# Experts' up and gate products in three passes on split weights and tokens, with activations in rings of three

**Profiler page.** The page is one execution under the profiler, slowest core; times in us unless marked ns, Lnnn a source line. Parts: engine busy times, 40 slices in busy tenths (PEclk is TensorE's granted clock), DMA queues, the critical chain, the costliest instruction groups (busy, mean ns, idle before and its releaser), DMA issues. The chain is left out here.

```text
span 656.9 us, 10356 instructions; the slowest of 8 cores (642.1 to 656.9 us)
## 1 busy us (share of the span) xinstructions
PE 565.4 (86%) x3872; PEld 442.3 (67%) x3872; DVE 351.1 (53%) x820; ACT 260.8 (40%) x433; POOL 248.1 (38%) x213
## 2 busy tenths in 40 slices
PE   4999958985989899678999996699989999987757
PEld 2667757874677556356587774476888879976634
DVE  5746536342374053254686653434688856789022
ACT  3557844221343221022376682337423562322111
POOL 1764552430340050020457674206345453455400
PEclk9999989999899999997799998789999999998779
DMA  7645028900990059831510100700331000000041
GB/s 199 153 136 140 2 97 303 299 2 1 285 298 34 1 180 307 221 83 40 172 42 17 34 17 1 277 0 1 129 126 63 1 0 1 1 1 0 1 159 66
DMA packets 31296, 63.92 MB, mean 97 GB/s; under 512 B 3008, under 2 KB 20856, under 8 KB 30608
## 3 DMA queue, kind: packets, MB, share of 16 engines
q1 hardware_dynamic: 29616, 60.20, 29.6%
q10 hardware_dynamic: 1632, 3.07, 1.4%
HBM read 56.99 MB, written 6.28 MB: 96 GB/s over the span
## 5 line engine op out<-in xcount | busy, mean ns | idle before, releaser
L590 PEld LDWEIGHTS xh_t<-tables,xh_soft 128*125 128x125 f32 x384 | 52.6, 210 | 16.8 <-issue 13.4
L590 PE MATMUL xh_t<-tables,xh_soft 128*125 128x128 f32 x384 | 61.0, 308 | 3.1 <-ACT xh_probsT L886 1.7
L886 ACT ACTIVATE xh_probsT<-xh_t 125x448 f32<-125x448 f32 x88 | 44.0, 544 | 27.3 <-PE xh_t L590 27.3
L877 ACT ACTIVATE xh_soft<-xh_soft,xh_neg_max 128x1500 f32<-128x1500 f32 x32 | 49.3, 1542 | 1.0 <-DVE xh_neg_max L696 1.0
L1214 PE MATMUL xg_o<-xgp_soft,xg_values 125*128 125x224 f32 x192 | 40.7, 372 | 4.9 <-DVE xg_attended L1376 4.9
L1214 PEld LDWEIGHTS xg_o<-xgp_soft,xg_values 125*128 125x128 f32 x192 | 38.1, 202 | 6.1 <-ACT xgp_soft L1436 4.8
L1488 POOL TENSOR_TENSOR xgp_added<-xgp_soft 125x672 f32<-125x672 f32 x16 | 25.8, 1627 | 38.9 <-ACT xgp_soft L1436 38.7
L1427 ACT ACTIVATE xg_values<-xg_s 125x512 f32<-125x512 f32 x24 | 14.4, 599 | 57.7 <-PE xg_s L1175 57.7
L690 DVE CUSTOM_DVE_ANT_0 xh_soft<-xh_s,xh_causal 128x500 f32<-128x500 f32 x48 | 31.2, 677 | 11.4 <-PE xh_s L579 10.6
L1337 DVE SCALAR_TENSOR_TENSOR xgp_soft<-xg_s,xg_rstd,xg_maskT 125x224 f32<-125x224 f32 x96 | 35.6, 444 | 3.0 <-PE xg_s L1190 3.0
L2718 PE MATMUL f1b_u<-f1e_wup,f_tokT 128*128 128x512 f32 (+1 forms) x68 | 31.4, 587 | 6.3 <-DMA f1e_wdown<-f_down 5.3
(11 more groups left out here) (488 smaller groups left out, 1506.9 us busy)
## 6 DMA issues: line engine op xcount, KB each, us to landing
f1e_wup<-f_up SPq DMA_DIRECT2D x16, 512.0 KB, 10.4
f_wq<-L_ffn_Wq SPq DMA_DIRECT2D x1, 4096.0 KB, 16.5
f1a_wo<-L_ffn_Wo SPq DMA_DIRECT2D x4, 1024.0 KB, 10.1
f1e_wdown<-f_down SPq DMA_DIRECT2D x16, 256.0 KB, 12.1
kept_rows<-ctx SPq DMA_DIRECT2D x2, 1500.0 KB
ctx_parts<-kept_high SPq DMA_DIRECT2D x4, 750.0 KB, 24.2
ctx_parts<-kept_low SPq DMA_DIRECT2D x4, 750.0 KB, 25.7
xh_raw<-ctxT SPq DMA_DIRECT2D x3, 750.0 KB, 7.7
```

What stands on the lines that cost most here:

```text
L590: mm = pe.transpose(bank[0:KC, i * 128:(i + 1) * 128], soft[m % KEYS][:, n * KC:(n + 1) * KC], ident)
L877: a.activation(soft[m % KEYS][:, :], soft[m % KEYS][:, :], ACT.Exp, bias=neg_max[:, m:m + 1], accum_out=sums[:, m:m + 1]).then_inc(s["exp_ ...
L886: a.activation(probsT[m % PROBS][:, 4 * q:4 * q + 4, :, :], by_query(bank), ACT.Copy).then_inc(copied, 1)
```

**Timings so far.**

| what | value |
|---|---|
| times of three runs | 658.82, 670.32, 682.0 us (median 670.32) |
| profiled execution | 658.69 us, span of its slowest core 656.9 us |
| 32-expert stage in it | first up product at 231.27 us, last result at 285.72 + 0.48 us |
| 8-expert stage in it | up products from 637.1 to 649.2 us |

**Task.**

```python
def _L1_ffn_ref(hidden_states, ...):           # the stage that the change acts on
    ...                                        # attention over each sequence gives x2; tokens = rmsnorm(x2)
    # router: 8 of 32 experts for each token, weights w[token, e]
    y = silu(h @ Wsg) * (h @ Wsu) @ Wsd        # the shared expert
    for e in range(32):                        # 256 -> 2 x 128 -> 256
        y = y + w[:, e] * ((silu(h @ Wg[e]) * (h @ Wu[e])) @ Wd[e])
    ...
x = x + tanh(g_xattn[i]) * Li_xattn(layernorm(x), ctx_2048)   # i = 0..3, in turn with
x = x + tanh(g_ffn[i]) * Li_ffn(layernorm(x))                 # the four feed-forward parts
```

**Change tried.** Where `ints` is given (the 32-expert stage), the up and gate products of job 2 on use weights and tokens split into a high and a low part in float32r: three passes, high by high, high by low, low by high. ScalarE makes the high parts by copies, VectorE the low part of the first half of each job's weights and of the tokens, GpSimd that of the second half; the parts stand in rings of three jobs. The first three jobs are split ahead of job 0 in ScalarE's and VectorE's order. `silu` and `act` become rings of LAG = 3 buffers, and TensorE's order is up(n), turn(n-2), down(n-3). GpSimd quantises in four pieces, behind jobs 9, 11, 13 and 15. The 8-expert stage keeps LAG = 2 and its float32 products.

```diff
--- before.py
+++ after.py
@@ -2539,10 +2539,10 @@
         v.wait_ge(s["v"], 2)
         v.reciprocal(self.inv[:, :], self.scale[:, :]).then_inc(s["inv"], 1)
 
-    def quantise(self, g):
+    def quantise(self, g, blocks):
         s = self.st.sem
         g.wait_ge(s["inv"], 1)
-        for i in range(4):
+        for i in blocks:
             row = self.rows[:, i, :]
             g.tensor_scalar(row, row, self.inv[:, i:i + 1], ROUND, ALU.mult, ALU.add).then_inc(s["p"], 1)
             g.wait_ge(s["p"], 2 * i + 1)
@@ -2675,18 +2675,23 @@
 
 
 
-    LAG = 2
+    WHOLE, PARTS = 2, 3
+    split = ints is not None
+    LAG = 3 if split else 2
     jobs, RING = weights.jobs, weights.ring
     with ExitStack() as ctx:
-        st = Stage(nc, ctx, name, "v routed silu_done acted sum_done added "
+        st = Stage(nc, ctx, name, "v routed silu_done acted sum_done added tok_high tok_low up_high up_low0 up_low1 "
                    + bank_sems("u", 3) + " " + bank_sems("t", 2))
         s, routed = st.sem, router.weights
         ub, tb = Banks(st, "u", 3), Banks(st, "t", 2)
         total = st.ps("total", [128, 512])
         ident = core.consts[:, C_IDENT:C_IDENT + 128]
         wup, wdown = weights.wup, weights.wdown
-        silu = [st.sb(f"silu{i}", [128, 2, INNER_E]) for i in range(2)]
-        act = [st.sb(f"act{i}", [128, 2, INNER_E]) for i in range(2)]
+        silu = [st.sb(f"silu{i}", [128, 2, INNER_E]) for i in range(LAG)]
+        act = [st.sb(f"act{i}", [128, 2, INNER_E]) for i in range(LAG)]
+        if split:
+            tok_high, tok_low = (st.sb(f"tok_{n}", [128, 2, 128], F32R) for n in ("high", "low"))
+            up_high, up_low = ([st.sb(f"up_{n}{i}", [128, 2, 2, 2 * INNER_E], F32R) for i in range(PARTS)] for n in ("high", "low"))
         actT = [st.sb(f"actT{i}", [128, 2, 128]) for i in range(2)]
         summed = st.sb("summed", [128, D])
         ub.number(*range(len(jobs)))
@@ -2714,6 +2719,18 @@
                     size = len(jobs[n])
                     weights.arrived(pe, n)
                     bank, filled = ub.take(pe, n)
+                    if split and n >= WHOLE:
+                        m = n - WHOLE
+                        pe.wait_ge(s["tok_low"], 1)
+                        pe.wait_ge(s["up_high"], m + 1)
+                        pairs = [(k, pair) for k in range(2) for pair in split_parts(
+                            tok_high[:, k, :], tok_low[:, k, :], up_high[m % PARTS][:, :, k, :], up_low[m % PARTS][:, :, k, :])]
+                        for i, (k, (lhsT, rhs)) in enumerate(pairs):
+                            if i == 1 or i == 4:
+                                pe.wait_ge(s[f"up_low{k}"], m + 1)
+                            mm = pe.matmul(bank[:, :].rearrange("p (e n) -> p e n", e=2), lhsT, rhs, start=(i == 0), stop=(i == len(pairs) - 1))
+                        mm.then_inc(filled, 1)
+                        return
                     for k in range(2):
                         mm = pe.matmul(bank[:, 0:size * 2 * INNER_E].rearrange("p (e n) -> p e n", e=size), tokT[:, k, :],
                                        wup[n % RING][:, 0:size, k, :], start=(k == 0), stop=(k == 1))
@@ -2723,7 +2740,7 @@
                     pe.wait_ge(s["acted"], n + 1)
                     bank, filled = tb.take(pe, n)
                     for i in range(len(jobs[n])):
-                        mm = pe.transpose(bank[:, i * 128:(i + 1) * 128], act[n % 2][:, i, :], ident)
+                        mm = pe.transpose(bank[:, i * 128:(i + 1) * 128], act[n % LAG][:, i, :], ident)
                     mm.then_inc(filled, 1)
 
                 def down(n):
@@ -2736,13 +2753,20 @@
                 for n in range(len(jobs) + LAG):
                     if n < len(jobs):
                         up(n)
-                    if 0 <= n - 1 < len(jobs):
-                        turn(n - 1)
+                    if 0 <= n - LAG + 1 < len(jobs):
+                        turn(n - LAG + 1)
                     if n >= LAG:
                         down(n - LAG)
 
             @block.vector
             def _(v):
+                def low(n):
+                    if split and n < len(jobs):
+                        m = n - WHOLE
+                        v.wait_ge(s["up_high"], m + 1)
+                        v.tensor_tensor(up_low[m % PARTS][:, :, 0, :], wup[n % RING][:, :, 0, :], whole(up_high[m % PARTS][:, :, 0, :]),
+                                        ALU.subtract).then_inc(s["up_low0"], 1)
+
                 def turned(n):
                     size = len(jobs[n])
                     bank, copied = tb.get(v, n)
@@ -2753,27 +2777,35 @@
 
                 router.vector(v, s, Tally())
                 v.wait_ge(s["routed"], 1)
+                if split:
+                    v.wait_ge(s["tok_high"], 1)
+                    v.tensor_tensor(tok_low[:, :, :], tokT[:, :, :], whole(tok_high[:, :, :]), ALU.subtract).then_inc(s["tok_low"], 1)
+                    for n in range(WHOLE, WHOLE + PARTS):
+                        low(n)
                 for n, job in enumerate(jobs):
                     v.wait_ge(s["silu_done"], n + 1)
                     bank, copied = ub.get(v, n)
-                    if n >= 2:
-                        tb.filled(v, n - 2)
+                    if n >= LAG:
+                        tb.filled(v, n - LAG)
                     for i, e in enumerate(job):
                         last = i == len(job) - 1
                         ups = bank[:, (2 * i + 1) * INNER_E:(2 * i + 2) * INNER_E]
                         if e == count:
-                            mm = v.tensor_tensor(act[n % 2][:, i, :], ups, silu[n % 2][:, i, :], ALU.mult)
+                            mm = v.tensor_tensor(act[n % LAG][:, i, :], ups, silu[n % LAG][:, i, :], ALU.mult)
                         else:
-                            mm = v.scalar_tensor_tensor(out=act[n % 2][:, i, :], in0=ups, scalar=routed[:, e:e + 1],
-                                                        in1=silu[n % 2][:, i, :], op0=ALU.mult, op1=ALU.mult)
+                            mm = v.scalar_tensor_tensor(out=act[n % LAG][:, i, :], in0=ups, scalar=routed[:, e:e + 1],
+                                                        in1=silu[n % LAG][:, i, :], op0=ALU.mult, op1=ALU.mult)
                     mm.then_inc(copied, 1)
                     ub.copied(v, n)
                     v.sem_inc(s["acted"], 1)
-                    if n:
-                        turned(n - 1)
+                    if n >= LAG - 1:
+                        turned(n - LAG + 1)
+                    if n >= WHOLE:
+                        low(n + PARTS)
                     if ints is not None and n == 1:
                         ints.find_scales(v)
-                turned(len(jobs) - 1)
+                for n in range(len(jobs) - LAG + 1, len(jobs)):
+                    turned(n)
                 v.wait_ge(s["sum_done"], len(jobs))
                 source = total[:, 0:D]
                 if residual is not None:
@@ -2785,24 +2817,43 @@
 
             @block.scalar
             def _(a):
+                def high(n):
+                    if split and n < len(jobs):
+                        weights.arrived(a, n)
+                        a.activation(up_high[(n - WHOLE) % PARTS][:, :, :, :], wup[n % RING][:, :, :, :], ACT.Copy).then_inc(s["up_high"], 1)
+
+                if split:
+                    a.activation(tok_high[:, :, :], tokT[:, :, :], ACT.Copy).then_inc(s["tok_high"], 1)
+                    for n in range(WHOLE, WHOLE + PARTS):
+                        high(n)
                 for n, job in enumerate(jobs):
                     ub.filled(a, n)
-                    if n >= 2:
-                        a.wait_ge(s["acted"], n - 1)
+                    if n >= LAG:
+                        a.wait_ge(s["acted"], n - LAG + 1)
                     size = len(job)
                     gates = ub.tiles[n % 3][:, 0:size * 2 * INNER_E].rearrange("p (e m) -> p e m", e=size)[:, :, 0:INNER_E]
                     if not scale_gate or job[0] == count:
-                        a.activation(silu[n % 2][:, 0:size, :], gates, ACT.Silu).then_inc(s["silu_done"], 1)
+                        a.activation(silu[n % LAG][:, 0:size, :], gates, ACT.Silu).then_inc(s["silu_done"], 1)
                     else:
                         if n == 1:
                             a.wait_ge(s["routed"], 1)
                         for i, e in enumerate(job):
-                            mm = a.activation(silu[n % 2][:, i, :], gates[:, i, :], ACT.Silu, scale=routed[:, e:e + 1])
+                            mm = a.activation(silu[n % LAG][:, i, :], gates[:, i, :], ACT.Silu, scale=routed[:, e:e + 1])
                         mm.then_inc(s["silu_done"], 1)
+                    if n >= WHOLE:
+                        high(n + PARTS)
             if ints is not None:
                 @block.gpsimd
                 def _(g):
-                    ints.quantise(g)
```

(9 more changed lines are left out.)

**Effect.** New time over old: 1.0201, so slower.

The changed kernel takes 670.12 us (median of 5 runs, 669.41 to 678.14); on the same chip the kernel before takes 658.82 us (median of 5). The ratio is 1.0201, 95% interval 1.0173 to 1.0229: 13 us slower by the ratio, where the two medians lie 11.3 us apart.

What follows compares the result with a forecast made beforehand. TensorE was taken to bound the 32-expert stage first, then weights over full DMA engines. TensorE's saving (0 to -1 us), start (+2.5) and end (+2.5) summed to about +4 us on 658.7: 663 us, range 654 to 676.

Steps and rivals of the forecast that it cites:

- no difference beyond 2%: Whole kernel: called most likely, chance 0.85, against faster 0.03 and slower 0.12.
- the delay at the stage's start: 32-expert stage's start: parts made before the first products issue the first reload about 2.5 us later, +2.5 us.
- the way to its end: After the last weights land: a high part (1.06 us) and GpSimd's low part (about 1.2 us), behind quantising, +2.5 us.
- TensorE sets the pace first and the weights later: 32-expert stage: TensorE paces the first part, up products 2.81 us apart; later weights do, DMA engines 0.99 busy.
- the 6 us saved on TensorE: 15 split jobs: six passes cost about 1.35 us instead of 1.7; nearly all turns into waiting, 0 to -1 us.
- the full queue carries that to the end: 32-expert stage: the saturated DMA queue carries the first reload's delay of about 2.5 us to the end.
- three low parts: Stage's start: VectorE makes three low parts of about 0.6 us each before its first product.
- the strongest way to clearly slower: ScalarE's in-order queue awaits weights three jobs ahead before each Silu: 1 us a job, 678 us; slower overall 0.12.

**Why the prediction was wrong.**

The prediction was about +4 us (663 us, range 654 to 676) and no difference beyond 2%. Measured is +13 us, a ratio of 1.0201 (1.0173 to 1.0229), three times the forecast change. The time of 670.12 us lies inside the range, but two terms of the sum were far too small: the delay at the stage's start and the way to its end.

The main cause: the change delays the first reload of the weight ring (the eight places for expert weights) from 5.9 to 11.8 us into the stage. The DMA engines stand still until that reload (share 0.00 from 234 to 242 us on core 0) and are full behind it (0.99 over 10 us in the middle), so the last weights are used 5.65 us later (mean of the cores). And the way from the last weights to the stage's end grows from 6.2 to 11.9 us, another 5.65 us. Together these are the 11.3 us by which the stage grew. Without weights split ahead of the first job the stage fell by 5.0 us, without split jobs at the end by 5.0 us, and with both 8.8 us were gone; the rest, 2.4 us, is what the rings of three with their new order cost alone.

Point by point:

- The prediction said that TensorE sets the pace first and the weights later, and that the 6 us saved on TensorE turn into waiting, 0 to -1 us. Right. With eight jobs in the middle split, the stage took 55.7 us against 55.6 us with none split. The DMA engines were 0.99 busy in the middle of the stage in the kernel before as well. Six passes do take less: they start 0.23 us apart at the full clock, where the four records of a float32 product start 0.43 us apart.
- It said that the first reload is issued about 2.5 us later, and that the full queue carries that to the end. The mechanism held, the size failed: it was 5.9 us. Of these, 4.0 us came from the weights split ahead of the first job (without them 7.8 us, with them 11.8), and 1.9 us from the order of lag three (5.9 to 7.8 us with nothing split). On core 0 the first product of VectorE came 4.65 us later (7.15, was 2.50): three low parts 1.88 us, as predicted (about 0.6 each); the tokens' low part 1.43 us, which the sum left out; and some 1.5 us by which GpSimd's subtractions beside it stretched the routing before, left out too. ScalarE's parts did not set the pace: its first Silu was done 2 us before VectorE came to that product. Behind it another 1.5 us came from the new order: VectorE's search for the quantisation scales (1.22 us and two small operations) now stands ahead of the first copy of activations, and the first down product waits for that copy.
- It said that after the last weights a high part and a low part on GpSimd add 2.5 us. The conversions were sized rightly, and three things were missed: the way grew by 5.65 us. With parts made two jobs ahead instead of three it was 9.9 us, 2.6 us more than the 7.3 us with the rings of three and nothing split; this is the conversions' share, with GpSimd's low part waiting behind a piece of quantising as the prediction said. The first thing missed is a longer drain by the third ring place, 1.1 us (7.3 against 6.2 us; from the last Silu to the last operation 5.3 us, was 4.2). The second is the order of ScalarE's queue, 0.9 us (10.84 against 9.93 us on cores whose TensorE kept its full clock): the parts of job n+3 stand ahead of the Silu of job n+1, so products of jobs whose weights had long landed waited for the last weights, and the last up product stood behind them. The third is TensorE's clock, 1.0 us in the mean: on five of eight cores it fell to 1.2 of 2.4 GHz behind waits of TensorE of over 2 us, and the way took 12.4 to 12.6 us instead of 10.84. With parts made two jobs ahead it fell there on none of the four cores read.
- It named as the strongest way to clearly slower that ScalarE waits for weights three jobs ahead before each next Silu, 1 us a job, 678 us. The wait is real, but not as a cost for each job: eight jobs in the middle that were split gave no loss. It costs mainly at the end, where no job is left to hide it. With parts made two jobs ahead the last reload went out 4.7 us earlier (34.7, was 39.4), but the last weights were used only 1.5 us earlier.

Open: the intervals of the single kernels' times overlap (without the early parts 1.0132, without the late ones 1.0139, rings alone 1.0107, only the middle split 1.0033), so the division rests on the stage's length in one profile each, good to about 1 us. The first reload and, at one clock, the way to the end are firmer: they differ by 0.3 us or less between most cores. The 1.0107 of the rings alone is drawn up by two of four executions (665.83 and 667.29 us) in which two cores had a granted clock of 0.91 to 0.92; the two others (658.95 and 660.91 us) lie at 1.006, near what the stage's 2.4 us give. Whether a change that splits only the middle is at all faster than the rings alone, as the ratios would have it and the stage lengths would not, is not settled.

**What to carry to other kernels.**

In a stage whose weights come through a ring on a DMA queue that is full once reloads begin, count what stands ahead of the first release of a ring place: here 5.9 us there came back as 5.65 us at the end, and faster products in the middle gained nothing. Count as well the way from the last weights to the end, with each engine's queue in order: work done n jobs ahead puts the current job's work behind data that has not arrived. Both ends can be kept on the short path, with conversions only where weights wait in the ring; that took back 8.8 of 11.3 us here. I would expect them to pay only where TensorE, not the DMA, ends the wait; no run here shows such a case.

**What the runs showed of the hardware.**

GpSimd's and VectorE's subtractions from SBUF did not run side by side. A low part of 512 columns took GpSimd 1.27 us alone and 1.77 us when VectorE's began just before it; three of VectorE's took 1.88 us with GpSimd idle and 4.06 us beside GpSimd's. A product of 32 columns on VectorE went from 0.19 to 1.17 us beside GpSimd's subtraction, a scaling of 32 columns by a column of sums (TENSOR_SCALAR) from 0.24 to 0.76 us, and a reduction in the same stretch stayed at 0.19 us. With GpSimd held back the first two took 0.19 and 0.24 us again. By the Trainium skill, "SBUF — State Buffer", section "SBUF: two separate sides", the two engines share a port pair as an exclusive lock for the whole instruction, which a VectorE operation with two SBUF inputs needs against a GpSimd one that reads SBUF; the traces agree, by the 1.17 us of the two-input product and the unchanged 0.19 us of the one-input reduction.

TensorE's granted clock was 1.00 in most windows of 2 us in the stage. On core 0 of the changed kernel it fell to 0.50 from 236 to 238 us and from 266 to 268 us, and to 0.55 from 288 to 290 us, each time behind an idle stretch of TensorE (2.71, 2.81 and 2.63 us); split passes then started 0.43 us apart instead of 0.23. The length of the idle stretch alone does not decide it: after 3.03 us of it, up to 281.11 us, the clock stayed at 1.00. At the stage's end the fall cost 1.6 us, by the cores that have it against those that have not. By the Trainium skill, "Trainium Architecture — The Big Picture", section "What this means for kernel authors", TensorE runs at 1.2 or 2.4 GHz depending on recent activity; the trace agrees, with 0.50 and 1.00 as the two levels.
